# Linear attention with routed experts: the context products of q taken in two sides of 64 rows on two tiles of the array

## The diff under test

Each group of four heads is cut into two sides of 64 rows, with two heads each. A side takes its own 64 rows of q and of the sums and only the columns that belong to its two heads: 64 of context and 2 of norm, for cosine and sine together 132 columns. The layout of the sums is turned so that these columns lie together: norm of two heads, 128 columns of context, norm of the other two. The 12 products of 128 rows x 264 columns of a tile become 24 of 64 rows x 132 columns, in turn from rows 0 to 63 and rows 64 to 127, with each side's results in PSUM banks of its own. VectorE's sum of cosine and sine parts, and its addition of the small constant to the norms, become two instructions each. The mask takes one piece of 132 columns in place of 128 and 4.

```diff
+SIDES, SW = 2, P // 2
+SC, SD = SW + HPG // SIDES, HPG // SIDES
...
+    heads = np.arange(HPG)
+    of_column = np.concatenate([heads[:SD], np.repeat(heads, HD), heads[SD:]])
+    c[:, C_MASK:C_HEAD] = p[:, None] // HD == of_column[None, :]
...
+        sides = ps[:, 0:4, :].rearrange("p a (q c) -> p (a q) c", q=2)
+        sin_part = work[:, 0, :, :].rearrange("p a (q c) -> p (a q) c", q=2)
...
-                        nc.scalar.activation(work[:, 0, :, :], ps[:, 0:4, 132:264], ACT.Copy,
+                        nc.scalar.activation(sin_part, sides[:, :, SC:2 * SC], ACT.Copy,
                                              scale=con[:, bass.ds(C_SIN + t, 1)]).then_inc(sin_ready, 1)
...
-                        nc.vector.scalar_tensor_tensor(
-                            o, ps[:, 0:4, 0:132], con[:, bass.ds(C_COS + t, 1)], work[:, 0, :, :],
-                            ALU.mult, ALU.add).then_inc(o_raw, 1)
+                        for r in range(SIDES):
+                            last = nc.vector.scalar_tensor_tensor(
+                                o[:, :, r * SC:(r + 1) * SC], sides[:, r * G:(r + 1) * G, 0:SC],
+                                con[:, bass.ds(C_COS + t, 1)], sin_part[:, r * G:(r + 1) * G, :], ALU.mult, ALU.add)
+                        last.then_inc(o_raw, 1)
...
-                        me.did(nc.vector.tensor_scalar(rden[:, :, :], o[:, :, P:P + HPG], NORM_EPS, None, ALU.add))
+                        for r in range(SIDES):
+                            me.did(nc.vector.tensor_scalar(rden[:, :, r * SD:(r + 1) * SD],
+                                                           o[:, :, r * (SD + P):r * (SD + P) + SD], NORM_EPS, None,
+                                                           ALU.add))
...
+                def in_sides(g, lhs, rhs):
+
+                    (a_hi, a_lo), (b_hi, b_lo) = lhs, rhs
+                    for part, (a, c) in enumerate(((a_hi, b_hi), (a_hi, b_lo), (a_lo, b_hi))):
+                        for r in range(SIDES):
+                            rows = slice(r * SW, (r + 1) * SW)
+                            dst = ps[:, SIDES * r + g // 2, g % 2 * HALF:g % 2 * HALF + 2 * SC]
+                            last = nc.tensor.matmul(dst.rearrange("p (t c) -> p t c", t=2), a[rows, :],
+                                                    c[rows, :, r * SC:(r + 1) * SC],
+                                                    start=g % 2 == 0 and part == 0, stop=g % 2 == 1 and part == 2,
+                                                    skip_group_check=True)
+                    return last
...
-                            last = product(ps[:, g, 0:264].rearrange("p (a c) -> p a c", a=2), (qh[:, g, :], ql[:, g, :]),
-                                           (sum_hi[:, g, :, :], sum_lo[:, g, :, :]), True, True)
+                            last = in_sides(g, (qh[:, g, :], ql[:, g, :]), (sum_hi[:, g, :, :], sum_lo[:, g, :, :]))
                         last.then_inc(ctx_done, 1)
...
-                            last = nc.tensor.transpose(ps[:, 6, g * P:(g + 1) * P], work[:, 1, g, 0:P], ident)
+                            last = nc.tensor.transpose(ps[:, 6, g * P:(g + 1) * P], work[:, 1, g, SD:SD + P], ident)
```

More of the change, by code:

```diff
@@ L63 @@
 EP = P // E
-C_IDENT, C_BLOCK, C_HEAD, C_LOWER, C_IOTA, C_COS, C_SIN, C_EIGHT, C_TILE, C_PCOL, C_FOLD, C_SAME, C_END = np.cumsum(
-    [0, P, P, HPG, P, P, NT, NT, 8, NT, 1, P + PW, P]).tolist()
+C_IDENT, C_MASK, C_HEAD, C_LOWER, C_IOTA, C_COS, C_SIN, C_EIGHT, C_TILE, C_PCOL, C_FOLD, C_SAME, C_END = np.cumsum(
+    [0, P, VW, HPG, P, P, NT, NT, 8, NT, 1, P + PW, P]).tolist()
 def constants():
@@ L73, in constants @@
     c = np.zeros((P, C_END), np.float32)
-    same = p[:, None] // NT == p[None, :] // NT
-    c[:, C_IDENT:C_BLOCK] = np.eye(P)
-    c[:, C_BLOCK:C_HEAD] = same
+    heads = np.arange(HPG)
+    of_column = np.concatenate([heads[:SD], np.repeat(heads, HD), heads[SD:]])
+    c[:, C_IDENT:C_MASK] = np.eye(P)
+    c[:, C_MASK:C_HEAD] = p[:, None] // HD == of_column[None, :]
     of_expert = p[:, None] // EP == p[None, :] // EP
@@ L151, in build @@
         idx = keep("idx", [P, B * SLOT_TILES], I32)
-        ident = con[:, C_IDENT:C_BLOCK]
+        ident = con[:, C_IDENT:C_MASK]
         same_block = con[:, C_SAME:C_END]
@@ L340, in _ @@
             load_x(0, 1)
-            sp.dma_start(ident, consts[:, C_IDENT:C_BLOCK]).then_inc(ident_in, 16)
+            sp.dma_start(ident, consts[:, C_IDENT:C_MASK]).then_inc(ident_in, 16)
             sp.dma_start(ch_rows, choice_w[:, :]).then_inc(ch_in, 16)
             load_weights(Q)
-            sp.dma_start(con[:, C_BLOCK:C_END], consts[:, C_BLOCK:C_END]).then_inc(table_in, 16)
+            sp.dma_start(con[:, C_MASK:C_END], consts[:, C_MASK:C_END]).then_inc(table_in, 16)
             load_weights(V)
@@ L347, in _ @@
                 sp.dma_start(bq[:, :], b_qkv[0:D].rearrange("(m p) -> p m", p=P)).then_inc(con_in, 16)
-            sp.dma_start(bv[:, :, 0:P], b_qkv[2 * D:3 * D].rearrange("(a g c) -> a g c", a=1, g=G).to_broadcast([P, G, P])
+            sp.dma_start(bv[:, :, SD:SD + P], b_qkv[2 * D:3 * D].rearrange("(a g c) -> a g c", a=1, g=G).to_broadcast([P, G, P])
                          ).then_inc(con_in, 16)
@@ L431, in _ @@
         def _(pool):
-            nc.gpsimd.memset(bv[:, :, P:VW], 1.0)
+            nc.gpsimd.memset(bv[:, :, 0:SD], 1.0)
+            nc.gpsimd.memset(bv[:, :, SD + P:VW], 1.0)
             pool.wait_ge(ch_in, 16)
@@ L1137, in _ @@
                         folded[:, half, :, :, :], ps[:, gs, 0:2 * VW].rearrange("p g (t c) -> p g t c", t=2),
-                        con[:, C_BLOCK:C_LOWER].rearrange("p (a b c) -> p a b c", a=1, b=1).to_broadcast([P, 2, 2, VW]),
+                        con[:, C_MASK:C_HEAD].rearrange("p (a b c) -> p a b c", a=1, b=1).to_broadcast([P, 2, 2, VW]),
                         ALU.mult).then_inc(sums_masked, 1)
@@ L1251, in step @@
                         me.wait()
-                        o4 = o[:, :, 0:P].rearrange("p g (h c) -> p g h c", h=HPG)
+                        o4 = o[:, :, SD:SD + P].rearrange("p g (h c) -> p g h c", h=HPG)
                         r4 = rden[:, :, :].rearrange("p g (h c) -> p g h c", c=1).to_broadcast([P, G, HPG, HD])
@@ L1513, in _ @@
                             last = nc.tensor.matmul(
-                                ps[:, g, 0:2 * VW].rearrange("p (t c) -> p t c", t=2)[:, :, a * PW:(a + 1) * PW],
+                                ps[:, g, 0:2 * VW].rearrange("p (t c) -> p t c", t=2)[:, :, SD + a * PW:SD + (a + 1) * PW],
                                 con[:, C_FOLD + (1 - a) * PW:C_FOLD + (1 - a) * PW + P],
```

## The computation

```python
def attn(x, W_qkv, b_qkv, W_out, b_out):             # x: (2, 4096, 512), 16 heads of 32
    q, k, v = split(x @ W_qkv + b_qkv)
    q_prime, k_prime = relu(q), relu(k)
    q_cos, q_sin = q_prime * cos_w, q_prime * sin_w   # cos_w, sin_w: by position
    k_cos, k_sin = k_prime * cos_w, k_prime * sin_w
    kv_cos = einsum('bhld,bhle->bhde', k_cos, v)
    kv_sin = einsum('bhld,bhle->bhde', k_sin, v)
    context = einsum('bhld,bhde->bhle', q_cos, kv_cos) + einsum('bhld,bhde->bhle', q_sin, kv_sin)
    norm = einsum('bhld,bhd->bhl', q_cos, k_cos.sum(2)) + einsum('bhld,bhd->bhl', q_sin, k_sin.sum(2))
    return (context / (norm[..., None] + 1e-4)) merged over heads @ W_out + b_out

xn = layernorm(x)
return x + attn(xn, ...) + ffn(xn, choice_w, w1, w2)  # ffn: 8 experts, each with its own chosen tokens
```

## Baseline

| | |
|---|---|
| median of three runs | 2392.46 us (2391.36 to 2393.04) |
| the profiled execution | 2391.86 us, its span 2390.0 us |
| busy, share of the span | PE 99%, PEld 84%, DVE 56%, ACT 35%, POOL 45% |
| granted TensorE clock | 0.9 or more in all 40 slices of the span |
| the chain that ended last, by engine | PE 94%, DVE 3%, DMA 1%, issue 1% |
| 340 to 480 us, inside the first batch's context stage | PE 140.00 us busy of 140.00, DVE 95.33, ACT 66.34, POOL 62.06, clock 1.00 |

### Its profile

The page is one execution under the profiler, slowest core; times in us unless marked ns, Lnnn a source line. Parts: engine busy times, 40 slices in busy tenths (PEclk is TensorE's granted clock), DMA queues, the critical chain, the costliest instruction groups (busy, mean ns, idle before and its releaser), DMA issues.

```text
span 2390.0 us, 34678 instructions
## 1 busy us (share of the span) xinstructions
PE 2360.0 (99%) x12586; PEld 2005.9 (84%) x12586; DVE 1348.1 (56%) x2654; ACT 833.0 (35%) x1458; POOL 1081.6 (45%) x959
## 2 busy tenths in 40 slices
PE   8999999999999999999999999999999999999998
PEld 7888988888999888888888888888888888888886
DVE  7787787667777778543543543543543543543441
ACT  4444444444454454322222222222223223223221
POOL 0100024400000256666666665665665666666661
PEclk9999999999999999999999999999999999999999
DMA  7555434445553445522522523523523523423222
GB/s 200 161 119 158 120 48 74 54 97 158 126 145 99 78 59 96 129 49 45 120 48 45 121 46 49 119 44 49 120 44 50 119 46 53 115 45 51 48 45 30
DMA packets 125884, 204.41 MB, mean 86 GB/s; under 512 B 28264, under 2 KB 53480, under 8 KB 125552
## 3 DMA queue, kind: packets, MB, share of 16 engines
q0 software_dynamic: 57088, 118.02, 28.6%
q1 hardware_dynamic: 68720, 85.48, 12.3%
HBM read 119.28 MB, written 100.93 MB: 92 GB/s over the span
## 4 chain that ended last, share of the span: by engine, by line
PE 94%; DVE 3%; DMA 1%; issue 1%; ACT 0%; SPq 0%; POOLq 0%; POOL 0%; DVEq 0%; ACTq 0%
PE ps L1332 30%; PE ps L1333 30%; PE ps L1334 29%; PE ps L1425 2%; PE ps L1562 1%; DMA normed_rows<-xo 1%; PE ps L1359 1%; DVE qT L1021 0%; DMA xo<-in_L_attn_x_dram 0%; PE ps L1528 0%; DVE xT_lo L871 0%; DVE stats L797 0%; SPq L324 0%; DVE work L1254 0%; DVE work L1027 0%
## 5 line engine op out<-in xcount | busy, mean ns | idle before, releaser
L453 POOL DMA_INDIRECT rows<-normed_rows,idx_row x512 | 542.8, 1060 | 156.1 <-issue 156.1
L1332 PE MATMUL ps<-xi_hi,w_hi 128*128 128x512 f32 x1024 | 403.8, 394 | 0.0
L1332 PE MATMUL ps<-w_hi,h_hi 128*128 128x512 f32 x1024 | 401.8, 392 | 0.0
L1333 PE MATMUL ps<-xi_lo,w_hi 128*128 128x512 f32 x1024 | 399.9, 391 | 0.0
L1333 PE MATMUL ps<-w_lo,h_hi 128*128 128x512 f32 x1024 | 398.9, 390 | 0.0
L1334 PE MATMUL ps<-w_hi,h_lo 128*128 128x512 f32 x1024 | 398.6, 389 | 0.0
L1334 PE MATMUL ps<-xi_hi,w_lo 128*128 128x512 f32 x1024 | 398.2, 389 | 0.0
L556 POOL DMA_INDIRECT out_dram<-y,idx x128 | 223.9, 1749 | 350.6 <-ACT y L779 341.5
L1297 DVE CAST h_hi<-hf 128x512 fp32r<-128x512 f32 x256 | 111.0, 434 | 411.8 <-ACT hf L759 411.5
L759 ACT ACTIVATE hf<-ps 128x512 f32<-128x512 f32 x256 | 153.1, 598 | 519.4 <-PE ps L1334 519.4
L779 ACT ACTIVATE y<-ps,gain 128x512 f32<-128x512 f32 x128 | 88.1, 688 | 460.8 <-PE ps L1334 460.8
(11 more groups left out here) (176 smaller groups left out, 4149.1 us busy)
## 6 DMA issues: line engine op xcount, KB each, us to landing
xo<-in_L_attn_x_dram SPq DMA_DIRECT2D x32, 512.0 KB, 4.7
normed_rows<-xo SPq DMA_DIRECT2D x32, 512.0 KB, 4.7
out_dram<-bo POOLq DMA_DIRECT2D x16, 1024.0 KB, 9.2
out_dram<-xo POOLq DMA_DIRECT2D x64, 256.0 KB, 4.0
w_raw<-in_L_ffn_w_dram SPq DMA_DIRECT2D x32, 512.0 KB
w_raw<-in_L_ffn_w_dram SPq DMA_DIRECT2D x8, 2048.0 KB, 8.6
xn<-normed_rows SPq DMA_DIRECT2D x96, 128.0 KB, 2.4
rows<-normed_rows,idx_row POOLq DMA_INDIRECT x512, 2.5
```

The source lines that it names most:

```text
L453: nc.gpsimd.indirect_dma_start(rows[:, tt, a, :], None, pieces[:, :], bass.IndirectOffsetOnAxis(ap=idx_row[:, b, tile, a:a + 1], axis=0)). ...
L1332: nc.tensor.matmul(dst, a_hi, b_hi, start=start, stop=False, skip_group_check=True)
L1333: nc.tensor.matmul(dst, a_hi, b_lo, start=False, stop=False, skip_group_check=True)
```

## Forecast, written ahead of the run

TensorE was taken as the limit in the context stage. With the two sides' loads together adding nothing and passages between array shapes paid, 2392 + 19 = 2411 us; the range was 2360 to 2482 us.

## Timing with the edit

The kernel now needs 0.73% more time.

| | before | after |
|---|---|---|
| median of eight runs | 2391.66 us (2390.12 to 2393.04) | 2409.40 us (2407.48 to 2410.92) |
| ratio after to before | | 1.0073, 95% interval 1.0062 to 1.0084 |
| the profiled execution, its span | 2390.0 us | 2406.2 us |
| busy PE, PEld, DVE | 99%, 84%, 56% | 99%, 83%, 56% |
| 340 to 480 us: PE, DVE busy | 140.00, 95.33 us | 140.00, 96.76 us |

The kernel is slower by 0.73%. The context products are half as wide, and TensorE is as busy as before.

A forecast was written before the change was run, and what follows sets the result against it.

The forecast's parts named there:

- Columns are not the price: Context products: start distance follows the 32-bit load of 128 columns, 0.11 us; columns alone would save 47 us in all.
- Loads of the two sides run together: Context products: a pair's two loads overlap, so a pair costs 0.11 to 0.12 us.
- likeliest case of three: Context stage: loads together and passages between array shapes paid, 2411 us.
- upper end of the stated range: Context products: loads one after the other, 1.3 us more a step, 84 us in all; range end 2482 us.
- Passages: Two array shape changes a step: if a 0.15 us tail runs out at each, 0.3 us more, 19 us in all.
- The pairs at the price of the products before: Context products: with loads together, 12 pairs at 0.11 to 0.12 us take what 12 products took.
- VectorE stays hidden: VectorE's tile work: two more small instructions, some 0.3 us, hidden as it ends 1.3 us before the transposes needing it.

## Afterwards

### Why the prediction came out

**Main cause.** The change made the kernel slower, from 2391.66 to 2409.40 us (ratio 1.0073, interval 1.0062 to 1.0084), because it halves the columns of products that already stood near the price of a load, and adds passages. What sets the time of a context product up to 132 columns is the load of its 32-bit stationary operand, about 0.11 us, and the products of 264 columns took 0.122 us; the change keeps twelve such times in a step, as twelve pairs of 0.112 us. What it adds is a passage from the whole array to the tiles and back in each of 64 steps, 0.29 us where it was measured by itself. In the trace the step of a tile grows from 4.87 to 5.10 us, with TensorE busy throughout in both. A third, smaller part is the clock, which falls to 1.2 GHz at the beginning of each batch's context stage and costs 3.3 us.

**Columns are not the price: right.** The prediction did not take half the columns for half the time; it read 0.11 us for each 32-bit weight load from transposes of 128 columns, from their loads, and from two products of 32 columns that it took to start equally far apart. The last of these readings was wrong: the two start 0.03 us apart, and only the product behind them comes 0.11 us later. The price came out all the same. On the chip, 24 products of 132 columns on all 128 rows took 0.11 us each, and the kernel 2474.57 us; halving the columns of the tiled products once more, to 66, left the time at 2408.17 us. That it is the price of the 32-bit load, and not of every product, the kernel before shows: products of 16 columns, each with a load of 128 columns of 16 bits, come 0.026 us apart. The Trainium skill, "TensorE: Matmul & The Clock Gate", section "LDWEIGHTS (loading the stationary operand)", says that a load goes by its number of columns and not by its rows, P / 1.2 ns, which is an estimate of 0.107 us for 128 columns. The traces agree for the 32-bit operands here, with 0.11 us on the whole array and 0.11 us for loads queued into one row half; the loads of 16 bits, 0.026 us apart, are faster than this rule.

**Loads of the two sides run together: right.** This was the likeliest case of three. With the two sides one after the other, at full clock the products took 2.44 us to the count in place of 1.49. With 256 columns in each tiled product they took 1.63 us, where one after the other would need some 2.8 us for the columns alone, by the 0.23 us of a product of 512. So a pair costs one load's time, 0.112 us. The upper end of the stated range, 2482 us for loads in a row, was too low by its own terms: 2392 us, 84 us for the loads and 19 us for the passages make 2495 us, and the kernel with one side after the other took 2515.45 us. The Trainium skill, "TensorEngine Tiling (Array Packing)", section "Key Properties", says that different tiles can load weights and multiply in parallel; these runs agree.

**Passages: the size right, the way it comes about only in part.** The prediction put 0.3 us on the two passages of a step, as twice the tail of 0.15 us by which a 512-column product outlasts the start of the next, 19 us in all. With a second way in and out in each step, and the products otherwise the same, the step grew by 0.29 us and the kernel by 20.4 us. In the changed kernel the same size can be read by places, against the kernel with the same narrow products on all 128 rows and no tiles: 0.08 us more before the first context product, 0.05 us more between the first pair and the second (0.16 in place of the usual 0.11 us), 0.09 us more from the last pair to the count, and 0.06 us more from the count to the transposes (0.25 in place of 0.19 us), together 0.28 us. So less than 0.1 us of each passage lies ahead of the first product of the new shape, where a tail that ran out whole would put 0.15 us, and that the rest is the tail is not shown. The Trainium skill, "TensorEngine Tiling (Array Packing)", section "Key Properties", also states that a change of tiling mode drains the engine, and the runs with one and two passages agree that it costs time.

**The pairs at the price of the products before: mis-sized.** The prediction put a pair at 0.11 to 0.12 us and let twelve pairs take what twelve products took, 0.122 us each. They come 0.112 us apart and give back about 0.12 us a step. Narrow products also put 0.05 us more between the count and the transposes, with no tiles at all (0.19 us in place of 0.14). The passages less the one and plus the other leave the 0.23 us by which the step grew.

**VectorE stays hidden: right.** Its divided instructions end the tile 1.35 us before the transposes need it, and TensorE waits for nothing in the steady steps.

**The clock was not in the sum.** The prediction had no term for the granted clock. The two slow steps at half clock cost 3.3 us here. With the 0.05 us a step at the transposes, some 3 us in all, and 0.9 us ahead of the first context product, this makes up for the 7 us or so that the pairs give back. That the whole, 19 us forecast and 17.7 us measured, agrees better than its terms do is luck.

### What to carry to other kernels

Before a product is made narrower, look at how far apart products and loads with the same kind of stationary operand start in a long row: here 132 columns took 0.11 us and 264 took 0.122 us, so a product was near the price of its load, and fewer columns gave almost nothing back. Do not take this from two narrow products alone, of which the first can be held up by the product ahead of it (here they started 0.03 us apart). Tiles that take turns let two loads and two products share that time (0.112 us a pair here), so they can pay where they replace two separate products (24 products on all rows took the kernel to 2474.57 us, as 12 pairs 2409.40 us), not where one whole-array product is split in two. Gather the tiled work between as few changes of the array's shape as the order allows, since one way in and one way out took 0.29 us of this step.

### What the runs showed of the hardware that was not expected

At the beginning of the context stage the granted clock fell from 2.4 to 1.2 GHz in every kernel whose context products had 66 or 132 columns, on tiles or on the whole array, and in neither kernel with 264 or 256 columns, although all of them have pauses of TensorE there. With 132 columns, loads queued into one row half, it went down for 3.4 us after every 10.2 us of the stage, while TensorE showed as busy all the time (steps of 7.60 and 6.05 us by turns), and that kernel took some 45 us more than its full-clock steps make, by an estimate from them. So narrow products can cost more than their own time; what exactly lets the clock fall stays open.
